# The second matmul stage of a mixture of experts over 128 rows, with its transfers and its bias moved

## The diff under test

The tiles t2 and dn_a keep the two experts of a token in the two halves of the partitions, and dstage2 takes one matmul over 128 rows for each token. The probabilities of the down layer are multiplied into dn_a as DVE empties dgather_a, and no longer into t2. ScalarE and DVE each copy one half of dstage1's result, in two copies. ScalarE empties all of dgather_b. The step spread makes its columns from the identity and a broadcast probability. One of the four input transfers is issued by ScalarE, and the second round's output is stored in two parts from two queues. GpSimd writes the two parts of the up bias out to 512 columns each, which stage2's first two matmuls read. PROGRAM has another order.

```diff
 def emptiers(step, r, i):
-    if r == 0 and step in ("dgather_b", "dgather_a"):
-        return "AD"[i % 2]
-            ... "dgather_b": "A", "dgather_a": "A", "dstage1": "D"}.get(step, "")
+            ... "dgather_b": "A", "dgather_a": "D", "dstage1": "AD"}.get(step, "")
...
-        dn_a = late[2][:, :].rearrange("q (g k a) -> q g k a", g=G, k=2)
-        t2 = late[3][:, :].rearrange("q (g k b) -> q g k b", g=G, k=2)
+        dn_a = late[2][:, :].rearrange("q (n a) -> q n a", n=HT)
+        t2 = late[3][:, :].rearrange("q (n b) -> q n b", n=HT)
...
+        def place_t2(copy, eng, bank, r, i, tau):
+            if r == 1:
+                eng.wait_ge(S["dstage2_filled"], CHUNKS)
+            n = G * tau + CHUNK * i
+            for k in range(2):
+                last = copy(t2[half(k), n:n + CHUNK, :], bank.rearrange("q (g k b) -> q g k b", g=CHUNK, k=2)[half(tau), :, k, :])
+            return last
...
+        def store(eng, r, t2h, ts):
+            at = TH * C * t2h + C * ts.start
+            eng.dma_start(out[HT * r:HT * r + HT, at:at + C * (ts.stop - ts.start)], ydn[r][half(t2h), ts, :].rearrange("p t c -> p (t c)"))\
+                .then_inc(S["out_stored"], 16)
 @block.sync
-            for r in range(2):
-                for t2h in range(2):
+            for r, t2h in ((0, 0), (1, 0), (1, 1)):
...
-                    sp.wait_ge(S[f"out_ready{r}"], 1 if r == 0 else 1 + TH // 2)
-                    for t2h in range(2):
-                        sp.dma_start(...)
+                    for part in range(2 if r else 1):
+                        sp.wait_ge(S[f"out_ready{r}"], 1 + part * TH // 2)
+                        ts = slice(TH // 2 * part, TH // 2 * part + TH // 2) if r else slice(0, TH)
+                        for t2h in range(1 if part else 2):
+                            store(sp, r, t2h, ts)
 @block.scalar
+            act.dma_start(xin[half(1), 0:TH, :].rearrange("p t c -> p (t c)"), x[0:HT, TH * C:2 * TH * C]).then_inc(S["x_loaded0"], 16)
...
+                    if r == 1:
+                        act.wait_ge(S["out_ready1"], 1 + TH // 2)
+                        store(act, 1, 1, slice(TH // 2, TH))
+                elif step == "dgather_b":
...
+                    emptied(copy(dn_b[:, :, :, CHUNK * i:CHUNK * i + CHUNK], filled(step, r, i).rearrange("q (b k g) -> q g k b", b=CHUNK, k=2)))
+                elif step == "dstage1":
+                    emptied(place_t2(copy, act, filled(step, r, i), r, i, 0))
 @block.vector
-                    last = V.tensor_tensor(prob_cols[:, r, :, :], g_of..., prob[:, r, la, :]..., ALU.mult)
...
+                elif step == "dgather_a":
+                    if r == 1:
+                        dve.wait_ge(S["dstage2_filled"], CHUNKS)
+                    emptied(V.tensor_tensor(dn_a[:, :, CHUNK * i:CHUNK * i + CHUNK], filled(step, r, i).rearrange("q (a n) -> q n a", a=CHUNK),
+                                            prob_dn[:, r, :].unsqueeze(2).broadcast_to([P, HT, CHUNK]), ALU.mult))
                 elif step == "dstage1":
-                    emptied(V.tensor_tensor(t2[:, at, :, :], filled(step, r, i)..., prob_dn[:, r, at, :]..., ALU.mult))
+                    emptied(place_t2(V.tensor_copy, dve, filled(step, r, i), r, i, 1))
 @block.gpsimd
+                    R.tensor_copy(bup_wide[:, 0, :].rearrange("p (g o) -> p g o", g=CHUNK), bup_two.unsqueeze(1).broadcast_to([P, CHUNK, F1])).then_inc(S["bias_widened"], 1)
+                    R.tensor_copy(bup_wide[0:F1, 1, :].rearrange("p (g o) -> p g o", g=CHUNK), bup_lo[:, :].unsqueeze(1).broadcast_to([F1, CHUNK, F1]))\
+                        .then_inc(S["bias_widened"], 1)
 @block.tensor
                 elif step == "stage2":
-                    M(bank..., same_f, bup_two.unsqueeze(1).broadcast_to([P, CHUNK, F1]), start=True, stop=False)
-                    M(bank..., same_f[0:F1, :], bup_lo[:, :].unsqueeze(1).broadcast_to([F1, CHUNK, F1]), start=False, stop=False)
+                    M(bank, same_f, bup_wide[:, 0, :], start=True, stop=False)
+                    M(bank, same_f[0:F1, :], bup_wide[0:F1, 1, :], start=False, stop=False)
...
                 elif step == "spread":
-                    close(M(begin(step, r, i)[:, 0:HT], tau_of, prob_cols[:, r, :, :].rearrange("n g k -> n (g k)"), start=True, stop=True))
+                    for k in range(2):
+                        last = M(bank[half(k), 0:HT], prob[:, r, 1, k:k + 1].broadcast_to([HT, HT]), ident[0:HT, 0:HT], start=True, stop=True)
...
                 elif step == "dgather_a":
-                        for tau in range(2):
-                            last = M(bank[half(tau), HT * p:HT * p + HT], tab[0][:, F1 * a:F1 * a + F1], hotA[r][:, tau, :, :], start=True, stop=True)
+                        for k in range(2):
+                            last = M(bank[half(k), HT * p:HT * p + HT], tab[0][:, F1 * a:F1 * a + F1], hotA[r][:, :, k, :], start=True, stop=True)
...
                 elif step == "dstage2":
-                        for k in range(2):
-                            for tau in range(2):
-                                to = HT * r + G * tau
-                                last = M(pair[to:to + G, D1 * g:D1 * g + D1], t2[half(tau), g, k, :], dn_a[half(tau), g, k, :], ...)
+                        for tau in range(2):
+                            to, n = HT * r + G * tau, G * tau + g
+                            last = M(pair[to:to + G, D1 * g:D1 * g + D1], t2[:, n, :], dn_a[:, n, :], ...)
```

The down layer's part of PROGRAM in the second round, before and after:

```diff
-dlogits.1.2 dlogits.1.3 dstage2.0.0 dstage2.0.1 dstage2.0.2 top2.1.1 dstage2.0.3 route.1.1 dgather_b.1.0 dgather_b.1.1 dgather_a.1.0 dgather_b.1.2
-dgather_b.1.3 end.0.0 end.0.1 prob.1.1 dgather_a.1.1 dgather_a.1.2 end.0.2 dgather_a.1.3 end.0.3 spread.1.0 dstage1.1.0 dstage1.1.1 dstage1.1.2
-dstage1.1.3 dstage2.1.0 dstage2.1.1 end.0.4 dstage2.1.2 dstage2.1.3 end.1.0 end.1.1 end.1.2 end.1.3 end.1.4
+dgather_a.0.3 dlogits.1.2 dlogits.1.3 dstage2.0.0 dstage2.0.1 dstage2.0.2 top2.1.1 prob.1.1 route.1.1 dstage2.0.3 spread.1.0 dgather_b.1.0
+dgather_a.1.0 end.0.0 end.0.1 dgather_b.1.1 dgather_b.1.2 dgather_a.1.1 dgather_b.1.3 dgather_a.1.2 dgather_a.1.3 dstage1.1.0 dstage1.1.1 dstage1.1.2
+dstage1.1.3 dstage2.1.0 dstage2.1.1 dstage2.1.2 dstage2.1.3 keep.1.3 end.0.2 end.0.3 end.0.4 end.1.0 end.1.1 end.1.2 end.1.3 end.1.4
```

More of the change, by code:

```diff
@@ L72 @@
 for _word in """
[L73 to L84, removed]
@@ L85 @@
-turn_a.1.3 dgather_a.0.1 dgather_b.0.2 dgather_a.0.2 dgather_b.0.3 stage2.1.0 gelu.1.0 spread.0.0 stage2.1.1 cols.1.0 stage1.1.3 gelu.1.1 stage2.1.2
-stage2.1.3 gelu.1.2 cols.1.1 dstage1.0.0 gelu.1.3 cols.1.2 dstage1.0.1 cols.1.3 dstage1.0.2 dstage1.0.3 dgather_a.0.3 dlogits.1.0 dlogits.1.1
-dlogits.1.2 dlogits.1.3 dstage2.0.0 dstage2.0.1 dstage2.0.2 top2.1.1 dstage2.0.3 route.1.1 dgather_b.1.0 dgather_b.1.1 dgather_a.1.0 dgather_b.1.2
-dgather_b.1.3 end.0.0 end.0.1 prob.1.1 dgather_a.1.1 dgather_a.1.2 end.0.2 dgather_a.1.3 end.0.3 spread.1.0 dstage1.1.0 dstage1.1.1 dstage1.1.2
@@ L89 @@
-dstage1.1.3 dstage2.1.0 dstage2.1.1 end.0.4 dstage2.1.2 dstage2.1.3 end.1.0 end.1.1 end.1.2 end.1.3 end.1.4
+norm1.0.0 norm1.0.1 xnT.0.0 norm1.1.0 setup.0.0 norm1.1.1 keep.0.2 qkv.0.0 qkv.0.1 squares.0.0 qkv.0.2 qkv.0.3 squares.0.1 xnT.0.1 qkv.0.4 qkv.0.5
+rms.0.0 parts.0.0 squares.0.2 kT.0.0 qT.0.0 qkv.0.6 qkv.0.7 tables.0.0 squares.0.3 scores.0.0 scores.0.1 scores.0.2 values.0.0 values.0.1 values.0.2
+scores.0.3 rms.0.1 parts.0.1 tables.0.1 kT.0.1 tables.0.2 qT.0.1 den.0.0 den.0.1 scores.0.4 scores.0.5 values.0.3 scores.0.6 scores.0.7 values.0.4
@@ new lines @@
+values.0.5 values.0.6 den.0.2 tables.0.3 den.0.3 dcopy.0.0 tables.0.4 tables.0.5 scores.1.0 scores.1.1 center.0.0 tables.0.6 sel.0.0 values.0.7
+ocopy.0.0 back.0.0 oT.0.0 values.1.0 wo.0.0 norm_y.0.0 norm_y.0.1 scores.1.2 norm_y.0.2 norm_y.0.3 norm2.0.0 norm2.0.1 scores.1.3 den.1.0 scores.1.4
+den.1.1 norm2.0.2 values.1.1 values.1.2 scores.1.5 scores.1.6 norm2.0.3 values.1.3 xt.0.0 scores.1.7 logits.0.0 den.1.2 den.1.3 x_bd.0.0 dcopy.1.0
+top2.0.0 x_bd.0.1 values.1.4 values.1.5 route.0.0 sel.1.0 gather_b.0.0 prob.0.0 values.1.6 gather_b.0.1 values.1.7 back.1.0 ocopy.1.0 oT.1.0
@@ new lines @@
+gather_b.0.2 wo.1.0 gather_b.0.3 norm_y.1.0 slotp.0.0 norm_y.1.1 stage1.0.0 gather_a.0.0 gather_a.0.1 norm_y.1.2 stage1.0.1 norm_y.1.3 turn_a.0.0
+stage1.0.2 gather_a.0.2 turn_a.0.1 turn_a.0.2 gather_a.0.3 turn_a.0.3 stage1.0.3 stage2.0.0 norm2.1.0 stage2.0.1 stage2.0.2 gelu.0.0 norm2.1.1
+norm2.1.2 cols.0.0 norm2.1.3 gelu.0.1 gelu.0.2 xt.1.0 logits.1.0 stage2.0.3 cols.0.1 cols.0.2 top2.1.0 prob.1.0 gelu.0.3 cols.0.3 route.1.0 x_bd.1.0
+gather_b.1.0 gather_b.1.1 x_bd.1.1 gather_b.1.2 dlogits.0.0 slotp.1.0 gather_b.1.3 dlogits.0.1 dlogits.0.2 gather_a.1.0 dlogits.0.3 turn_a.1.0
@@ new lines @@
+gather_a.1.1 gather_a.1.2 top2.0.1 stage1.1.0 stage1.1.1 route.0.1 gather_a.1.3 turn_a.1.1 turn_a.1.2 stage1.1.2 turn_a.1.3 dgather_b.0.0 prob.0.1
```

(90 more changed lines are left out.)

## The program it belongs to

```python
x = x + ln(attention(ln(x)))     # 2 heads of 64, RMS-normed q and k, no mask
x = x + ln(ffn(ln(x)))           # per core: 128 tokens of 1024 numbers

def kmoe(x, W_router, A, B, scale, bias):          # once up, once down
    vals, idx = top_k(x @ W_router.T, 2)           # 64 experts, 2 chosen
    probs = softmax(vals)
    Y = einsum('nkoi,nij,nkpj->nkop', A[idx], xs, B[idx])
    return einsum('nkop,nk->nop', Y, probs) * scale + bias
h = gelu(kmoe(x, up))            # 32x32 -> 64x64 for each token
y = kmoe(h, down)                # 64x64 -> 32x32
```

## The kernel as it stood

| | |
|---|---|
| Time, median of 3 | 155.23 us (155.21 to 155.92) |
| The profiled execution's own time, and its span | 154.43 us, 152.6 us |
| PE, weight loads, DVE, ACT busy | 115.5, 71.1, 103.4, 80.0 us |
| Matmuls | 2108 |
| Chain that ended last | PE 57%, DVE 17%, ACT 11%, issue 8%, DMA 3% |

### Its profile

How to read it: one execution, slowest core, us unless ns; L and a number is a source line. 1 busy time by engine, 2 the same in 40 slices (tenths; PEclk the granted TensorE clock), 3 DMA queues, 4 the chain that set the end, 5 groups by cost and what they waited for, 6 DMA issues and landing times.

```text
span 152.6 us, 4908 instructions; the slowest of 8 cores (150.4 to 152.6 us)
## 1 busy us (share of the span) xinstructions
PE 115.5 (76%) x2108; PEld 71.1 (47%) x2108; DVE 103.4 (68%) x337; ACT 80.0 (52%) x128; POOL 9.0 (6%) x13
## 2 busy tenths in 40 slices
PE   0039677999999996899797786987999987795200
PEld 0024342233264222356564554576879886685100
DVE  0388589970659995878989879989347808650491
ACT  2123869459363679961374999758189005900010
POOL 5000000000194000000000000000000000030000
PEclk9999999999999999999999999999999999999955
DMA  4799999000000000000000000000000000030003
GB/s 96 200 306 189 232 189 333 9 4 0 0 0 4 0 0 2 0 4 2 0 4 0 4 0 0 4 0 9 0 4 6 4 4 4 4 71 6 0 0 71
DMA packets 2853, 6.75 MB, mean 44 GB/s; under 512 B 784, under 2 KB 1424, under 8 KB 2448
## 3 DMA queue, kind: packets, MB, share of 16 engines
q1 hardware_dynamic: 2256, 6.05, 15.8%
q10 hardware_dynamic: 576, 0.40, 1.4%
HBM read 5.92 MB, written 0.52 MB: 42 GB/s over the span
## 4 chain that ended last, share of the span: by engine, by line
PE 57%; DVE 17%; ACT 11%; issue 8%; DMA 3%; SPq 0%; DVEq 0%; ACTq 0%
PE psum L856 8%; PE psum L844 7%; PE psum L1014 6%; PE psum L955 5%; PE psum L998 5%; PE psum L931 4%; ACT pT L411 4%; PE psum L943 3%; DVE early L709 3%; DMA xin<-in_x 3%; PE psum L825 3%; DVE early L715 3%; PE psum L868 2%; ACT x_bd L369 2%; PE psum L964 1%
## 5 line engine op out<-in xcount | busy, mean ns | idle before, releaser
L411 ACT ACTIVATE pT<-psum,shift,exp_scale 128x1024 f32<-128x1024 f32 x16 | 18.6, 1201 | 9.8 <-PE psum L844 9.7
L856 PE MATMUL psum<-pT,early 128*64 128x512 f32 x64 | 16.1, 608 | 0.0
L1014 PE MATMUL psum<-late 64*32 64x32 f32 x512 | 9.1, 193 | 3.4 <-issue 3.4
L955 PE MATMUL psum<-early,tt 64*64 64x64 f32 x256 | 9.2, 221 | 2.0 <-DVE early L715 2.0
L1014 PEld LDWEIGHTS psum<-late 64*32 64x32 f32 x512 | 8.5, 110 | 4.6 <-issue 4.6
L369 ACT ACTIVATE x_bd<-xt 32x256 f32<-32x256 f32 x16 | 10.3, 645 | 0.2
L955 PEld LDWEIGHTS psum<-early,tt 64*64 64x64 f32 x256 | 8.1, 135 | 3.9 <-DVE early L715 2.6
L943 PEld LDWEIGHTS psum<-early,x_bd 64*64 64x64 f32 x256 | 8.0, 135 | 3.5 <-issue 2.7
L818 PE MATMUL psum<-cst,xn 128*128 128x128 f32 x8 | 1.7, 348 | 10.3 <-ACT xn L383 10.3
L943 PE MATMUL psum<-early,x_bd 64*64 64x64 f32 x256 | 8.7, 220 | 1.0 <-DVE early L709 1.0
L931 PE MATMUL psum<-up_tab,hot_up 64*128 64x512 f32 x32 | 8.8, 633 | 0.9 <-issue 0.6
(11 more groups left out here) (155 smaller groups left out, 229.9 us busy)
## 6 DMA issues: line engine op xcount, KB each, us to landing
late<-in_a_down SPq DMA_DIRECT2D x2, 512.0 KB, 11.3
late<-in_b_down SPq DMA_DIRECT2D x2, 512.0 KB, 15.3
wdn<-in_w_down SPq DMA_DIRECT2D x1, 1024.0 KB, 17.5
xin<-in_x SPq DMA_DIRECT2D x4, 128.0 KB, 4.7
up_tab<-in_a_up SPq DMA_DIRECT2D x1, 512.0 KB, 6.5
up_tab<-in_b_up SPq DMA_DIRECT2D x1, 512.0 KB, 9.1
out<-ydn SPq DMA_DIRECT2D x4, 128.0 KB, 2.4
cst<-in_shape_consts SPq DMA_DIRECT2D x1, 272.0 KB, 15.6
```

Of the source, the lines that this page charges most:

```text
L411: A.activation(pT[:, n % SLOTS, :, :].rearrange("p h q -> p (h q)"), bank_pair(step, r, i), ACT.Exp, bias=shift[:, 0:1], scale=exp_scale[: ...
L856: last = M(bank_at(O_BANK)[half(h), :], vv[:, i, DH * h:DH * h + DH], pT[:, n % SLOTS, h, :], start=i == 0, stop=i == T - 1)
L955: last = M(bank[half(tau), F1 * p:F1 * p + F1], tt[half(tau), g, :], up_a[half(tau), g, :], start=False, stop=p == CHUNK - 1)
L1014: last = M(pair[to:to + G, D1 * g:D1 * g + D1], t2[half(tau), g, k, :], dn_a[half(tau), g, k, :], start=False, stop=k == 1 and g % (G // 2 ...
```

## On the chip

The edit saved 4.0% of the run time.

The changed kernel takes 149.31 us (148.62 to 149.93) against 155.22 us, a ratio of 0.9598 (95% interval 0.9548 to 0.9649): 5.9 us less. The profiled execution took 149.35 us, with a span of 147.3 us against 152.6.

What follows compares the result with a forecast made beforehand. From 98 us on, mostly TensorE's chain of waits was taken to bound the kernel, with a bare second-round tail. 2.2 + 2.2 + 1.0 + 0.6 + 0.5 + 0.5 + 0.5 - 1.0 = 6.5 us off 155.2 gave 148.7, range 146.0 to 152.5.

Steps and rivals of the forecast that it cites:

- The main cause: dstage2, both rounds: 128 matmuls of 128 rows a round instead of 256 of 64, both savings on the chain.
- 4.4 us of matmuls: dstage2: halving its matmuls gives back about 2.2 us in each of two rounds, both on the chain.
- Full height costs a matmul nothing here: dstage2: 128-row matmuls cost no more than 64-row ones, from means of 224 ns (dlogits) and 219 ns (dstage1).
- about 1 us: Second round's dstage2: shorter instruction streams save about 1 us of the 1.57 and 1.24 us of issue between matmuls.
- The gain from the input's second queue: Input load: a second queue saves about half a microsecond of issue ahead of a 4.7 us transfer.
- The wide bias: Stage2's up bias: contiguous columns replace 0.32 us matmuls and may give 0.5 us in all.
- the split output: Output store: splitting it saves as much as the input's second queue, counted as 0.5 us.
- The 0.6 us for moving gathers from ScalarE to DVE: Round 1: ScalarE empties four gathers, not eight of 0.62 us; DVE takes the others, worth about 0.6 us.
- 1 us for new waits: Loss of about 1 us: gathers of A await down probabilities, t2 needs two copies, DVE has end.0 between them.

## Afterwards

### Why the prediction came out nearly right, and which of its steps did not

Forecast were 148.7 us, 146.0 to 152.5; measured are 149.31. The main cause was named rightly, and its 5.4 us were sized well. Other steps missed, and their errors met with opposite signs.

The figures below are means of the eight cores, where nothing else is said. dstage2 is the down layer's second matmul stage. A stall is time in which TensorE waits and nothing in the profile holds it.

- **The number of dstage2's matmuls is the main cause.** Halving it alone in the kernel before, by leaving one expert out, gives 148.41 us, 7.1 us less; doubling it alone in the changed kernel gives 156.58, 7.3 us more. All of the change but the layout gives 156.12 us, no gain. The forecast had 4.4 us of matmuls and 1.0 us of stalls, 5.4 in all; in the traces the two rounds' dstage2 go from 12.22 to 7.05 us, 5.2 less. The two single steps move more because more stalls move with them: leaving an expert out takes 2.3 us of stalls away, doubling brings 3.1, and the change takes away 1.2.
- **"Full height costs a matmul nothing here" held.** A matmul of 32 columns takes 17.4 ns with 128 rows and 17.3 with 64, by 129 in 2.25 us and 128 in 2.22.
- **The stalls' "about 1 us" came out in sum and not by rounds.** It was taken from the second round alone, whose stalls fall from 2.5 to 0.7 us. The first round's stall grows from 0.65 to 1.21 us, which the forecast had not; that the sum fits is luck. A stall comes about every 128 matmuls with their weight loads, the content of one instruction packet of 16 KB, and behind the same matmul on every core where it shows. With 64 columns in each matmul, 128 of them took 3.72 us and no stall was left on any core; with 32 columns they took 2.4 us and waited 1.2 on the slowest core. In the traces of all these kernels, every one of the 132 stalls in dstage2, 0.14 to 1.80 us long, ends 1.2 to 1.6 us after a packet of instructions has landed. So dstage2 is bound by how fast instructions arrive, and a matmul saved is two instructions saved.
- **The gain from the input's second queue was mis-sized at half a microsecond, and did not last.** With the input put back on one queue the kernel takes 150.59 us, 1.3 more. The first statistics start 1.3 us earlier after the change. The spared issue is 0.64 us of it, as forecast; that the transfer then also lands sooner after its issue was overlooked. This half of the input now goes ahead of ScalarE's weights, which may be why; that was not tried alone. At the start of the first round's dstage2 the lead is gone: 120.4 us after, 119.9 before.
- **The wide bias and the split output were worth nothing, where 0.5 us each was counted.** The bias matmul takes 390 ns from 512 written columns as from 64 repeated ones; the repeated read had never been slow. On the slowest cores the tail from DVE's last operation to the end went from 3.26 to 3.19 us, because the last issue on SyncE queues behind two others.
- **The 0.6 us for moving gathers from ScalarE to DVE, less 1 us for new waits, had the wrong sign in sum.** The stretch from the first round's dstage2 to the second's, where these steps of the second round lie, gets 1.05 us shorter (10.07 to 9.02). With the new order but the old layout it is 10.4 us; on the cores whose clock stays at 1.00 there it is 10.0, against 8.7 after. So the gain comes from the layout and its division between the engines and not from the order; which part of it gave it was not tried alone. The first round does show a price: on the slowest core DVE works through its copies of t2 and then four products at 681 ns each, and TensorE waits 0.5 us for the last before dstage2.
- **What the new order does in the middle was missing from the sum.** DVE copies two blocks of columns ahead of the one-hot matrix that TensorE waits for. TensorE's idle time there goes from 0.59 to 1.59 us on the slowest cores, and on six of eight cores the granted clock then falls to 0.50. With that one step turned round the clock stays at 1.00 on all eight cores there and the kernel takes 148.31 us, 1.0 less, with intervals that overlap. An earlier fall, at 63 to 68 us on six cores and on none before, stays even so.

So the total came out close because errors of opposite sign met. dstage2 gave 5.2 us for 5.4. The stretch between the rounds gave 1.05 us where the forecast had 0.4 of loss. Ahead of dstage2 1.0 us of gain was counted for input and bias and 0.5 was lost, and the output's 0.5 did not come. Together that is 5.75 us of span against the 6.5 forecast.

What stays open is how the loss between the input and the first dstage2 divides between the order, DVE's copies and the clock's two falls; only the one step of the order was tried.

### What to carry to other kernels

Where hundreds of small matmuls run back to back, compare their pace with the stalls that end in nothing the profile shows. If such a stall comes every 256 instructions, fewer and larger matmuls pay beyond their own time, and more columns in the same number cost little. Count such stalls in every round: here one round lost 1.8 us of them and the other gained 0.6. Before crediting an earlier start, look at all cores and follow the lead from milestone to milestone: here a lead of 1.3 us was gone before the stage that paid.

### What the runs showed of the hardware

TensorE stalled in dstage2 although nothing in the profile held it. The stall depended on how fast instructions were used up: 1.21 us behind 113 matmuls of 17 ns, none at 29 ns. In one core of the kernel with the one step of the order turned round, the granted clock was 0.68 during the stage before (128 matmuls in 5.43 us instead of 3.96), and the stall shrank to 0.14 us:

```profile
128.03 5.43 PE psum L1010 x128
...
134.00 1.95 PE psum L1025 x114
135.96 0.14 issue
```

On four more cores, two of the kernel with one input queue and one each of the changed kernel and the one with the turned step, that stage also ran in part at a clock of 0.50, and none of them has a stall in the dstage2 behind it. So the instructions arrive while the slower stage runs. What is waited for shows in the times of the instruction queue's packets, each of 16,384 bytes: the 0.14 us stall ends 1.46 us after one has landed, and all 132 stalls in dstage2, in seven kernels and on their eight cores, end 1.2 to 1.6 us after one (median 1.4). The Trainium skill, "Runtime: NRT & Kernel Launch", section "Instruction fetch mechanics", says that an engine's instructions are refilled in blocks of 16 KiB, which is 256 instructions, and that the cost of crossing into the next block is mostly hidden. This case's packets agree with the block (two fewer for 512 fewer instructions in dstage2). The cost is not hidden here: the stalls of short matmuls last 0.5 to 1.8 us on most cores.
